# A fused encoder-layer kernel: weight sums and fused products split from PSUM, low parts of plain weights on GpSimd, gathers and factor loads re-queued

### What is the reference?

```python
h = einsum('bct,bcd->bdt', x, Wcond[condition])
q, k, v = h @ Wq.T, h @ Wk.T, h @ Wv.T               # rope on q and k
x = x + softmax(q @ k.T / 4 + causal) @ v @ Wo.T
z = x @ W.T + 2 * sum_over_top2(gate_e * (x @ A_e.T) @ B_e.T)   # gates from x @ Wr.T + 5 * onehot(language)
x = x + z @ Wf.T + bias + sum_e coeffs_e * scales_e * (z @ Af_e.T) @ Bf_e
```

### What does the change do?

- The sum of weight and update stays in the PSUM bank of the update, and both its high part (ScalarE) and its low part (VectorE) are read from there; before, VectorE wrote the sum to SBUF and both were read from SBUF.
- The fused products are split in the same way: VectorE adds the identity to a 128-column block in PSUM and later subtracts the high part from PSUM. The copy to SBUF by VectorE and the subtraction by GpSimd go away. The banks of the fused products change places.
- The low parts of the output projection's weight (`wo_low`), of the router (`router_low`) and of the fourth chunk of `w2b2` go from VectorE to GpSimd.
- `language_biases` moves from body 0 to the start; the last `rope` sum of body 0 goes from GpSimd to VectorE.
- The low-rank factors are loaded by one transfer, not two. Of the first tile's four gathers two go to ScalarE's queue, between the first and the second chunk of the attention weights. The first `mix_high` and `mix_low` stand before the fourth chunk's split.
- In the last but one body the transposes of queries and keys go ahead of an `output_layers`.

```diff
-                for b in range(SEQ_PER_TILE):
+                for b in range(SEQ_PER_TILE if (n, t) != (0, 0) else SEQ_PER_TILE // 2):
...
-            def fused_low(m):          # GpSimd
-                pool.wait_ge(sm["fused_h"], m + 1)
...
+            def wo_low(c):             # GpSimd
+                pool.wait_ge(sm["wo_h"], c + 1)
+                subtract(wo_lo[:, c, :], wo_raw[:, c, :], wo_hi[:, c, :], sm["wo_l"])
+
+            def router_low():
+                pool.wait_ge(sm["a2r_h"], 1)
+                subtract(fw_lo[:, :, 0:ROUT], a2r_sb[:, :, :], fw_hi[:, :, 0:ROUT], sm["a2r_l"])
...
             act.dma_start(cw[:, 0:2, :], cs).then_inc(sm["cw_in"], 16)
-            for e in range(2):
-                act.dma_start(afbf_sb[:, e::2, :], afbf[:, e::2, :]).then_inc(update_in[e], 16)
-            for c in range(C):
+            act.dma_start(afbf_sb[:, :, :], afbf).then_inc(sm["update_in"], 16)
+            act.dma_start(wqkv_raw[:, 0, :], wqkv[:, 0, :]).then_inc(wqkv_in[0], 16)
+            act.wait_ge(sm["cond_in"], 16)
+            act.wait_ge(sm["zeroed"], 1)
+            for b in range(SEQ_PER_TILE // 2, SEQ_PER_TILE):
+                which = act.value_load(cond_sb[0:1, b:b + 1], min_val=0, max_val=15)
+                act.dma_start(wbd[S * b:S * b + S, 0, S * b:S * b + S],
+                              wcond[bass.ds(which, 1)].rearrange("a c d -> (a c) d")).then_inc(w_in[0], 16)
+            for c in range(1, C):
                 act.dma_start(wqkv_raw[:, c, :], wqkv[:, c, :]).then_inc(wqkv_in[c], 16)
...
             def full_weight(m):        # VectorE
...
-                nc.vector.tensor_tensor(wfull[:, m, :], update_bank(m)[:, :], wfull[:, m, :],
-                                        ALU.add).then_inc(sm["wfull_sb"], 1)
+                nc.vector.tensor_tensor(update_bank(m)[:, :], update_bank(m)[:, :], wfull[:, m, :],
+                                        ALU.add).then_inc(sm["wfull_sum"], 1)
 
             def full_low(m):
                 dve.wait_ge(sm["wfull_h"], m + 1)
-                low(wfull_lo[:, m, :], wfull[:, m, :], wfull_hi[:, m, :], sm["wfull_l"])
-
-            def fused_weight(m):
+                low(wfull_lo[:, m, :], update_bank(m)[:, :], wfull_hi[:, m, :], sm["wfull_l"])
+
+            def add_identity(m):
                 dve.wait_ge(sm["wprod"], C + m + 1)
-                if m >= 2:
-                    dve.wait_ge(sm["fused_l"], m - 1)
-                nc.vector.tensor_copy(fused[:, m % 2, :], b_out[m % 2][:, :]).then_inc(sm["fused_sb"], 1)
+                block_m = fused_bank(m)[:, P * m:P * m + P]
+                nc.vector.tensor_tensor(block_m, block_m, ident, ALU.add).then_inc(sm["fused_sum"], 1)
+
+            def fused_low(m):
+                dve.wait_ge(sm["fused_h"], m + 1)
...
                 if k == 0:             # body 0, VectorE
-                    fused_weight(3)
+                    rope_add(n, 1)
                 if pair(p):
                     finish(p, 0)
                 row_max(n, 0)
+                if k == 0:
+                    add_identity(3)
...
                 o_low(k, 0)
-                if k == 0:
-                    wo_low(0)
-                    router_low()
-                    language_biases()
...
                 k_low(n, 1)
                 q_low(n, 1)
+                if k == 0:
+                    fused_low(3)
```

More of the change, by code:

```diff
@@ L82, in program @@
         bias_sb = sb("bias_sb", [P, D])
-        fused = wfull[:, 2:4, :]
         fw_hi, fw_lo = pair_of("fw", [P, C, FW])
@@ L158, in update_bank, with fused_bank @@
             return [b_out0, b_out1, b_s, b_out0][m]
+        def fused_bank(m):
+            return b_out[(m + 1) % 2]
         def x1_parts(p):
@@ L167, in gated_columns @@
             return output_banks(p, t)[0][:, HALF:HALF + P]
-        names = """const_in cond_in cw_in wf_in w2_in wo_in a2r_in bias_in zeroed wqkv_h wqkv_l wo_h wo_l
-            scaled wprod wfull_sb wfull_h wfull_l w2b2_h w2b2_l w2b2_l_pool fused_sb fused_h fused_l a2r_h a2r_l
+        names = """const_in cond_in cw_in update_in wf_in w2_in wo_in a2r_in bias_in zeroed wqkv_h wqkv_l wo_h wo_l
+            scaled wprod wfull_sum wfull_h wfull_l w2b2_h w2b2_l fused_sum fused_h fused_l a2r_h a2r_l
             mixed hT_h hT_l q_done kv_done rope_terms roped v_out qT kT qT_h qT_l kT_h kT_l kbd_h kbd_l
@@ L177, in program @@
         x_in = [sem(f"x_in{t}") for t in range(2)]
-        update_in = [sem(f"update_in{e}") for e in range(2)]
         w_in = [sem(f"w_in{t}") for t in range(2)]
@@ L260, in _ @@
             sp.dma_start(const[:, :], consts).then_inc(sm["const_in"], 16)
+            sp.dma_start(ids[:, :], lang).then_inc(sm["ids_in"], 16)
             sp.dma_start(xt[:, 1, :], x_t[1]).then_inc(x_in[1], 16)
@@ L264, in _ @@
             v_to_dram(0, 0)
-            sp.dma_start(ids[:, :], lang).then_inc(sm["ids_in"], 16)
             load_tokens(1, 1)
@@ L268, in _ @@
             v_to_dram(0, 1)
-            sp.wait_ge(sm["w2b2_l"], 1)
-            sp.wait_ge(sm["w2b2_l_pool"], C - 1)
+            sp.wait_ge(sm["w2b2_l"], C)
             sp.dma_start(wo_raw, wo).then_inc(sm["wo_in"], 16)
@@ L321, in x1_low @@
                 subtract(lo[:, 2 * h:2 * h + 2, :], x1[:, 2 * h:2 * h + 2, :], hi[:, 2 * h:2 * h + 2, :], sm["x1_l"])
-            def fused_low(m):
-                pool.wait_ge(sm["fused_h"], m + 1)
[L325 to L328, removed]
+            def wo_low(c):
[4 more added lines that the diff above has]
+                subtract(fw_lo[:, :, 0:ROUT], a2r_sb[:, :, :], fw_hi[:, :, 0:ROUT], sm["a2r_l"])
             def w2b2_low(c):
                 pool.wait_ge(sm["w2b2_h"], c + 1)
-                subtract(w2b2_lo[:, c, :], w2b2_raw[:, c, :], w2b2_hi[:, c, :], sm["w2b2_l_pool"])
+                subtract(w2b2_lo[:, c, :], w2b2_raw[:, c, :], w2b2_hi[:, c, :], sm["w2b2_l"])
             def body(k):
@@ L342, in body @@
                 if k == 1:
-                    fused_low(C)
+                    router_low()
                 rope_sum(n, 0)
@@ L349, in body @@
                 if k == 0:
-                    fused_low(0)
+                    wo_low(0)
                 normalise(k, 2)
@@ L356, in body @@
                 if k == 0:
-                    fused_low(1)
+                    wo_low(1)
                 k_blocks_low(n, 0)
-                if k > 0:
-                    normalise(k, 3)
-                if k in (0, PAIRS - 2):
+                normalise(k, 3)
+                if k == 0:
+                    shift(n, 0)
+                    wo_low(2)
+                    wo_low(3)
+                elif k == PAIRS - 2:
                     rope_sum(n, 1)
-                    if k == 0:
-                        normalise(k, 3)
                     shift(n, 0)
@@ L369, in body @@
                     rope_sum(n, 1)
[L370 to L376, removed]
+            for c in range(C):
+                w2b2_low(c)
             k_blocks_low(0, 0)
-            w2b2_low(2)
             shift(0, 0)
@@ L481, in full_high @@
             def full_high(m):
-                act.wait_ge(sm["wfull_sb"], m + 1)
-                nc.scalar.copy(wfull_hi[:, m, :], wfull[:, m, :]).then_inc(sm["wfull_h"], 1)
+                act.wait_ge(sm["wfull_sum"], m + 1)
+                nc.scalar.copy(wfull_hi[:, m, :], update_bank(m)[:, :]).then_inc(sm["wfull_h"], 1)
             def fused_high(m):
-                act.wait_ge(sm["fused_sb"], 2 * m + 2 if m < C else 2 * C + 1)
+                if m < C:
+                    act.wait_ge(sm["fused_sum"], m + 1)
+                else:
+                    act.wait_ge(sm["wprod"], 2 * C + 1)
                 dst = fw_hi[:, m, ROUT:FW] if m < C else bc_hi[:, :]
-                nc.scalar.copy(dst, fused[:, m % 2, :]).then_inc(sm["fused_h"], 1)
+                nc.scalar.copy(dst, fused_bank(m)[:, :]).then_inc(sm["fused_h"], 1)
             def body(k):
@@ L495, in body @@
                 k_blocks_high(k, 1)
+                if k == 0:
+                    fused_high(1)
                 exps(k, 1)
@@ L511, in body @@
                     x1_high(p, 0)
-                if k == 0:
-                    fused_high(1)
                 k_high(n, 0)
@@ L536, in body @@
                     value_copy(n, 1)
-                exps(n, 0)
                 if k == 0:
                     fused_high(3)
+                exps(n, 0)
                 if pair(p):
@@ L550, in _ @@
             wqkv_high(0)
+            load_products()
             wqkv_high(1)
-            load_products()
             wqkv_high(2)
+            mix_high(0, 0)
             wqkv_high(3)
-            mix_high(0, 0)
             load_rest()
@@ L559, in _ @@
             full_high(1)
+            full_high(2)
             w2b2_high(0)
-            full_high(2)
             mix_high(0, 1)
@@ L619, in rope_cosines @@
             def rope_cosines(n, t):
-                if (n, t) == (0, 0):
-                    dve.wait_ge(sm["const_in"], 16)
```

(68 more changed lines are left out.)

### Where does the old version spend its time?

One profiled execution on the slowest core, in us unless ns is written; L12 is line 12 of the kernel. 1 busy time (PEld: TensorE's weight loads), 2 busy tenths in 40 slices (PEclk: granted clock), 3 DMA queues, 4 the chain that ended last, 5 costly groups with the idle time before them and its releaser, 6 DMA issues.

```text
span 313.5 us, 6119 instructions
## 1 busy us (share of the span) xinstructions
PE 298.5 (95%) x2146; PEld 268.2 (86%) x2146; DVE 210.1 (67%) x501; ACT 141.6 (45%) x359; POOL 155.3 (50%) x138
## 2 busy tenths in 40 slices
PE   6698999869999999999999999999999999999995
PEld 5377787758989898989989998989898998898995
DVE  0579885798648676577558664867566856876453
ACT  1456285363443636262725554363636362634220
POOL 1037356858663566356634665456635573653100
PEclk9999999998999999999999999999999999999999
DMA  6981401130204130233004120422030200402001
GB/s 204 364 301 20 171 15 42 13 110 7 45 2 118 49 74 4 54 102 83 7 6 147 48 43 0 120 70 54 1 88 33 52 1 5 120 3 102 33 36 67
DMA packets 34111, 22.02 MB, mean 70 GB/s; under 512 B 21666, under 2 KB 27938, under 8 KB 33826
## 3 DMA queue, kind: packets, MB, share of 16 engines
q1 hardware_dynamic: 32242, 16.12, 18.3%
q10 hardware_dynamic: 1840, 5.52, 5.0%
HBM read 16.39 MB, written 5.24 MB: 69 GB/s over the span
## 4 chain that ended last, share of the span: by engine, by line
PE 79%; DVE 12%; DMA 3%; ACT 2%; POOL 2%; ACTq 1%; issue 1%; DVEq 0%
PE b_out L975 27%; PE b_qkv L975 24%; PE b_s L975 7%; PE b_po L1067 5%; PE b_po L1051 4%; PE b_mix L985 3%; DMA wqkv_raw<-wqkv_dram 3%; PE b_out L1137 2%; PE b_qkv L1022 2%; PE b_out L1135 1%; DVE wfull_lo L609 1%; DVE rope_sin L635 1%; PE b_out L1127 1%; DVE rope_cos L628 1%; PE b_po L975 1%; DVE rowsum L667 1%
## 5 line engine op out<-in xcount | busy, mean ns | idle before, releaser
L297 POOL TENSOR_TENSOR wqkv_raw<-wqkv_raw,rowmax 128x512 f32<-128x512 f32 x32 | 34.1, 1065 | 54.1 <-DVE rowmax L663 54.1
L975 PE MATMUL b_out<-fw_hi,wfull_hi 128*128 128x324 f32 x208 | 49.7, 312 | 0.6 <-DVE afbf_sb L756 0.6
L302 POOL TENSOR_TENSOR wqkv_raw<-wqkv_raw,rowinv 128x512 f32<-128x512 f32 x32 | 33.7, 1053 | 26.4 <-DVE rowinv L671 26.4
L975 PE MATMUL b_qkv<-wqkv_hi,hT_hi 128*128 128x256 f32 (+1 forms) x120 | 41.4, 345 | 3.5 <-DVE QT_lo L609 2.5
L975 PE MATMUL b_qkv<-wqkv_hi,hT_lo 128*128 128x256 f32 (+1 forms) x120 | 41.3, 344 | 0.0
L975 PE MATMUL b_qkv<-wqkv_lo,hT_hi 128*128 128x256 f32 (+1 forms) x120 | 41.2, 344 | 0.0
L458 ACT ACTIVATE wqkv_raw<-wqkv_raw 128x512 f32<-128x512 f32 x32 | 20.2, 632 | 45.4 <-POOL wqkv_raw L297 45.4
L444 ACT ACTIVATE Kbd_hi<-kT_hi,const 128x128 fp32r<-128x128 f32 x128 | 39.2, 393 | 0.0
L975 PEld LDWEIGHTS b_out<-fw_hi,wfull_hi 128*128 128x128 f32 x208 | 35.8, 188 | 1.6 <-DVE afbf_sb L756 0.8
L314 POOL TENSOR_TENSOR Kbd_lo<-kT_lo,const 128x512 fp32r<-128x512 f32 x32 | 34.0, 1085 | 1.4 <-DVE kT_lo L609 1.4
L975 PE MATMUL b_out<-fw_lo,wfull_hi 128*128 128x324 f32 x104 | 32.2, 310 | 0.0
(11 more groups left out here) (193 smaller groups left out, 764.0 us busy)
## 6 DMA issues: line engine op xcount, KB each, us to landing
xt<-x_dram SPq DMA_DIRECT2D x16, 256.0 KB, 2.9
wfull<-xT_dram SPq DMA_DIRECT2D x8, 512.0 KB, 3.5
out_dram<-afbf_sb SPq DMA_DIRECT2D x16, 256.0 KB, 2.1
wqkv_raw<-wqkv_dram ACTq DMA_DIRECT2D x4, 384.0 KB, 8.3
w2b_raw<-w2b_dram ACTq DMA_DIRECT2D x1, 1280.0 KB, 8.5
afbf_sb<-afbf_dram ACTq DMA_DIRECT2D x2, 512.0 KB, 5.6
wbd<-wcond_dram SPq DMA_DIRECT2D x64, 4.0 KB, 1.8
wfull<-wf_dram ACTq DMA_DIRECT2D x1, 1024.0 KB, 5.3
```

The lines of the kernel that those rows point to most:

```text
L297: nc.gpsimd.tensor_tensor(att[:, u % 2], att[:, u % 2], m, ALU.subtract).then_inc(sm["shifted"], 1)
L302: nc.gpsimd.tensor_tensor(att[:, u % 2], att[:, u % 2], r, ALU.mult).then_inc(sm["normed"], 1)
L975: last = nc.tensor.matmul(dst, a, b, start=(first and c == 0 and n == 0), stop=(final and c == len(chunks) - 1 and n == 2))
```

### How fast was the old version?

| | before |
|---|---|
| median of 3 runs (lowest, highest) | 316.09 us (315.04, 316.29) |
| the profiled execution | 315.35 us; its span 313.5 us, mean granted clock 0.993 |
| busy, share of the span | TensorE 95%, VectorE 67%, GpSimd 50%, ScalarE 45% |
| chain that ended last | TensorE 79%, VectorE 12%, DMA 3%, ScalarE 2%, GpSimd 2% |
| DMA | 22.02 MB, 364 GB/s in the second of 40 slices, the fullest |

### Did it help?

Change in run time: -2.5%.

The kernel after takes 308.12 us (307.92 to 308.26 over four runs); its ratio to the kernel before is 0.9754, with a 95% interval from 0.9732 to 0.9776. The span of the profiled execution falls from 313.5 to 306.1 us, by 7.4 us.

What follows compares the result with a forecast made beforehand. The prediction took TensorE as the limit over most of the span, with VectorE setting the order up to 80 us. Terms of 4.0, 1.0 and 0.5 us sum to 5.5 us: 316.1 less 5.5 is 310.6 us, between 307.5 and 313.9.

Steps and rivals of the forecast that it cites:

- body-0 term: 60 to 70 us: operations leaving VectorE regain 2.8 us of TensorE's idle time and 1.2 us of clock: 4.0 us.
- term for the weight sums: 23 to 32 us: low parts read from PSUM shorten to 0.7 us, one leaves VectorE: 1.0 of 1.40 us idle.
- term for the start: At the start: earlier mix and later fourth-chunk split give about 0.5 us, gathers on ScalarE's queue taking some back.
- statement that what is won early stays: From 80 us on TensorE hardly waits, so the early gain stays; no size of its own.
- way to the other side: Slower case: gathers delay attention weights 2 us, GpSimd's five more low parts delay softmax as much: 318 us; slower 0.05.

### Why was the prediction right, and where its sum was not?

**The forecast of 310.6 us was right in its direction and within its range, and its main step, that TensorE waits for VectorE in the first passes through the pairs, held; but it was short of the 8 us gained by 2.5 us, because its terms were too small and one loss was missing.** The main cause of the gain is that in body 0, the first pass, VectorE no longer works off subtractions and a cast in SBUF while GpSimd works in SBUF too, so that TensorE no longer waits 2.55 us for the low part of the next queries and its clock doesn't fall behind that wait. With the first two bodies alone put back to their old form the kernel took 313.04 us for 308.12 us, 4.92 us more, with TensorE idle from 64 to 66 us and a granted clock of 0.63 and 0.52 in the four microseconds after.

**The body-0 term, forecast as 4.0 us, was near in size, its reason right only in part.** The prediction counted operations that leave VectorE, at their lengths in the trace: 1.35, 1.81 and 1.26 us. It expected the low queries some 4 us sooner, and in this stretch they came 3.95 us sooner; TensorE gained 4.77 us. Of the 3.68 us of idle time between 60 and 70 us that the prediction laid to this wait, only 2.55 belong to it; the clock, credited with 1.2 us, gave back more, with query products of 4.23 us for 6.02 us. But the lengths were not the operations' own. With these operations alone put back on VectorE they took 0.96, 0.71 and 0.16 us, and the kernel 309.74 us. With two needless subtractions on GpSimd besides, they took 0.96, 1.82 and 1.26 us, and the kernel 312.14 us. So the moved operations alone don't explain the gap, and the copy that went away, though no run put it back alone, explains little of it: with its identity it took 1.14 us, and the rope's sum and the identity that stand in its place take 1.10 us. It took VectorE's operations in SBUF and GpSimd's low parts of the fused products at the same time, and the change took away both. Whether moving the operations would have been enough with the fused products left to GpSimd was not tried. The Trainium skill, "SBUF — State Buffer", section "Who interferes with whom", says that a VectorE instruction with two inputs in SBUF contends with a GpSimd instruction that reads SBUF, that copies and casts may do so in their two-port forms, that reductions do not, and that one with at most one input in SBUF does not outside those forms. The trace agrees: the subtractions stretch to 1.82 us and the cast to 1.26 us, while in the old kernel, beside GpSimd's products in SBUF, a row maximum took 0.67 us and a low part read from PSUM 0.67 us, no longer than elsewhere.

**The term for the weight sums, forecast as 1.0 us, was mis-sized.** Up to 53 us, past the start, TensorE gained 1.79 us. The prediction saw that reading from PSUM would shorten the low parts from 2.03 us to 0.7 us, and capped what this is worth at TensorE's idle time between 30 and 40 us in the old trace. With the sums alone written to SBUF again the kernel took 312.01 us, 3.89 us more. Part of that is the clock: it fell to 0.50, its lower level, behind the idle time, and the fused product took 4.32 us for 2.77 us. The old kernel, which started 2 us later, kept its clock there (1.00 from 30 to 40 us). The 1.55 us that the clock cost there, and that the old kernel didn't pay, would be why the parts don't add up, though no run undid several of them together: undone one by one, the bodies, the sums, the factors and the transposes come to 4.92 + 3.89 + 1.76 - 1.09 = 9.48 us, and together they gave 7.96 us.

**The term for the start, forecast as 0.5 us, was mis-sized too.** The prediction priced the order of the first mix and the gathers, and left out the loading of the factors by one transfer. The first key and value product came 2.05 us sooner, and with two transfers again, all else as in the new kernel, 1.73 of these went away and the kernel took 309.88 us. The 0.32 us left are near the 0.5 us forecast for the rest. With two transfers the product waited not for the factors but for the attention weights loaded behind them: ScalarE's part of the third chunk's split began at 13.17 us for 10.78 us. Why one transfer lands sooner than two of half the size was not tried; nor was the earlier loading of the last layer's weight (issued at 7.97 us for 11.15 us), which the change holds too.

**The statement that what is won early stays was right up to body 6, the last but one, and wrong there.** TensorE was 8.61 us ahead from 70 to 250 us and 7.49 us ahead at 271.76 us of the old trace. The prediction had no term for the transposes that the change puts ahead of the output layers there. With them alone put back the kernel took 307.03 us, 1.09 us less than the new kernel; the choice of experts began 1.33 us earlier and the row sums 1.28 us earlier. In the new kernel's chain of waits, shown here in part, the transposes wait for GpSimd's rope sum, the output layers start after them, and VectorE's choice of experts, which needs the layers and stands ahead of the row sums, holds those back:

```profile
256.88 1.55 POOL qk L306
...
258.47 0.33 PE b_qkv L1018
258.80 0.44 PE b_qkv L1020 x4
259.23 1.79 PE b_out L973 x12
...
261.05 0.18 DVE logits L725
...
261.69 0.58 DVE rowsum L671
```

**The way to the other side did not come about.** The gathers ahead of the attention weights were feared to cost 2 us: two of them took ScalarE's queue 1.45 us, and the fourth chunk's split still began at 12.72 us for 13.49 us. GpSimd was feared to be slowed by five more low parts, but the five of the fused products left it as six came, so it had one more, and one rope sum less. It was busy 151.6 us for 155.3 us; a part of that is that its operations met VectorE's less often too (its 32 instructions for the low parts of the key blocks took 32.6 us for 34.0 us). The gathers were not tried alone.

### What carries over to other kernels?

- Before an operation is moved off VectorE, compare its length with that of the same shape elsewhere in the trace. Where one takes two or three times as long, look at what GpSimd does at that moment; taking one of its inputs from PSUM, or moving either engine's work to another time, won the difference here without removing any work.
- A gap of TensorE is worth more than its length when the clock falls behind it, and it did not fall behind every gap here. So the parts of a change don't add up: undo them one at a time, and read each against the trace that it belongs to.
- When a change bundles many parts, look late in the span as well: the new kernel is still 1.1 us slower than its own variant with one order put back.

### What did the runs show of the hardware?

- A subtraction of 128x512 elements with both inputs in SBUF took 0.69 us on VectorE while GpSimd had nothing to do, and 2.03 us beside a GpSimd subtraction, in one and the same kernel (the one before).
- Two subtractions on GpSimd for which nobody waited cost the kernel 2.40 us by way of VectorE: a cast of 128x16 elements that needs 0.16 us took 1.26 us beside them.
- The granted clock fell to 0.50 in a window of two microseconds right after TensorE had been idle for 2.21 us of six (28 to 34 us with the sums in SBUF), and to 0.50 and 0.52 behind single waits of 2.55 us (the kernel before) and 2.58 us (the first two bodies put back). It stayed at 1.00 behind one of 2.38 us, across two windows in which it was busy 0.79 and 0.83 us of two each (62 to 66 us with the low parts back on VectorE and the two subtractions added on GpSimd), as the windows of that kernel show:

```profile
62.00:64.00 2.00, 0.79 (x4) 0.33 (x2) 1.86 (x6) 1.22 (x5) 0.29 (x2) 1.00 0.02 3
64.00:66.00 2.00, 0.83 (x4) 0.72 (x5) 2.00 (x5) 0.00 (x0) 0.81 (x1) 1.00 0.02 2
66.00:68.00 2.00, 2.00 (x10) 1.64 (x9) 1.97 (x4) 0.00 (x0) 0.98 (x1) 1.00 0.03 8
```

- With one transfer of 1024 KB for the factors VectorE could scale both halves from 7.00 us on; with two of 512 KB it scaled the first from 5.83 us and the second from 8.88 us, and the attention weights behind them came later too.
